# Moving the product and the running maximum within VectorE's round of a segment-softmax stage

### Which function is being tuned?

```python
q = (x @ Wq + bq).reshape(N, heads, C)
k = (x @ Wk + bk).reshape(N, heads, C)
v = (x @ Wv + bv).reshape(N, heads, C)
e = (edge_attr @ We).reshape(E, heads, C)
key_e = k[src] + e
alpha = jnp.sum(q[dst] * key_e, axis=-1) / jnp.sqrt(jnp.asarray(C, x.dtype))
m = jax.ops.segment_max(alpha, dst, num_segments=N)
p = jnp.exp(alpha - m[dst])
denom = jax.ops.segment_sum(p, dst, num_segments=N)
w = p / (denom[dst] + 1e-16)
msg = (v[src] + e) * w[..., None]
agg = jax.ops.segment_sum(msg.reshape(E, heads * C), dst, num_segments=N).reshape(N, heads, C)
```

### Which lines change?

In VectorE's round the product with the query moves from behind the peak to behind `ends`. The update of the running maximum (`fresh`) moves ahead of the second half of the sum's update (`summed`), directly behind the peak, and `drop` moves ahead of the reduction to `alpha`, which becomes the round's last instruction. The operations, their tiles and their waits stay as they are.

The order before, by what is written: key and value sum, message, scan, ends, shown, rescaled, peak, prod, summed, fresh, alpha, drop. After: key and value sum, message, scan, ends, prod, shown, rescaled, peak, fresh, summed, drop, alpha.

```diff
                     V.tensor_tensor(out=ends[:, ended % SMALL], in0=prefixT[bank].rearrange("p (j h) -> p j h", j=J),
                                     in1=last.to_broadcast([P, J, H + 1]), op=ALU.mult).then_inc(E["ends"].sem, 1)
+                if has(multiplied, ITEMS):
+                    E["query"].wait(dve, multiplied)
+                    E["kv"].wait(dve, multiplied)
+                    E["alpha"].wait(dve, multiplied - 1)
+                    V.tensor_tensor(out=prod[:], in0=key(multiplied), in1=ps_q[multiplied % 2][:], op=ALU.mult)                     .then_inc(E["prod"].sem, 1)
...
                 if has(raised, ITEMS):
                     E["shown"].wait(dve, raised)
                     V.tensor_reduce(peak[:, raised % 2], shown[:, raised % 2].rearrange("p j h -> p h j"), AX.X, ALU.max)                     .then_inc(E["peak"].sem, 1)
-                if has(multiplied, ITEMS):
-                    E["query"].wait(dve, multiplied)
-                    E["kv"].wait(dve, multiplied)
-                    E["alpha"].wait(dve, multiplied - 1)
-                    V.tensor_tensor(out=prod[:], in0=key(multiplied), in1=ps_q[multiplied % 2][:], op=ALU.mult)                     .then_inc(E["prod"].sem, 1)
+                if has(raised, ITEMS):
+                    kept = g.run_max[:, ds(tile_max_of.at(raised), 1), 0:H].rearrange("p t h -> p (t h)")
+                    E["peak"].wait(dve, raised)
+                    E["kept_max"].wait(dve, raised - 1)
+                    V.tensor_tensor(out=fresh[:, raised % FRESH], in0=peak[:, raised % 2], in1=kept, op=ALU.max)                     .then_inc(E["fresh_max"].sem, 1)
                 if has(summed, ITEMS):
                     E["rescaled"].wait(dve, summed)
                     flat = sums.rearrange("p t c -> p (t c)")
                     V.tensor_tensor(out=flat, in0=flat, in1=partial[bank], op=ALU.add)                     .then_inc(E["summed"].sem, 1)
                 if has(raised, ITEMS):
-                    kept = g.run_max[:, ds(tile_max_of.at(raised), 1), 0:H].rearrange("p t h -> p (t h)")
-                    E["peak"].wait(dve, raised)
-                    E["kept_max"].wait(dve, raised - 1)
-                    V.tensor_tensor(out=fresh[:, raised % FRESH], in0=peak[:, raised % 2], in1=kept, op=ALU.max)                     .then_inc(E["fresh_max"].sem, 1)
+                    E["fresh_max"].wait(dve, raised)
+                    E["factor"].wait(dve, raised - 2)
+                    V.tensor_tensor(out=drop[:, raised % 2], in0=kept, in1=fresh[:, raised % FRESH], op=ALU.subtract)                     .then_inc(E["drop"].sem, 1)
                 if has(multiplied, ITEMS):
                     E["prod"].wait(dve, multiplied)
                     V.tensor_reduce(alpha[:, multiplied % ALPHAS, :, 0:H],
                                     prod[:].rearrange("p j (h c) -> p j h c", h=H), AX.X, ALU.add)                     .then_inc(E["alpha"].sem, 1)
-                if has(raised, ITEMS):
-                    E["fresh_max"].wait(dve, raised)
-                    E["factor"].wait(dve, raised - 2)
-                    V.tensor_tensor(out=drop[:, raised % 2], in0=kept, in1=fresh[:, raised % FRESH], op=ALU.subtract)                     .then_inc(E["drop"].sem, 1)
```

### Where does the old version spend its time?

One profiled execution on the slowest core, in us unless ns is written; L12 is line 12 of the kernel. 1 busy time (PEld: TensorE's weight loads), 2 busy tenths in 40 slices (PEclk: granted clock), 3 DMA queues, 4 the chain that ended last, 5 costly groups with the idle time before them and its releaser, 6 DMA issues. The chain is left out here.

```text
span 7133.0 us, 172653 instructions
## 1 busy us (share of the span) xinstructions
PE 5709.2 (80%) x39803; PEld 4501.8 (63%) x39803; DVE 4515.9 (63%) x12911; ACT 3367.2 (47%) x8069; POOL 4765.7 (67%) x4738
## 2 busy tenths in 40 slices
PE   3688888889766567777777777776889999999997
PEld 2677777778764366666666666673555555666666
DVE  4344445555567677788889999994444555555554
ACT  2334444445444445555556666662334444444442
POOL 0677777777773277777777777752777777777760
PEclk7787888899887666777778888987999999999999
DMA  2455555666543666666667776756444555555552
GB/s 78 125 142 144 150 150 156 157 165 168 133 92 103 201 183 185 189 188 191 193 195 200 207 207 198 211 156 178 108 110 112 116 118 119 122 123 121 123 117 63
DMA packets 1111078, 1069.51 MB, mean 150 GB/s; under 512 B 399272, under 2 KB 882780, under 8 KB 1110068
## 3 DMA queue, kind: packets, MB, share of 16 engines
q1 hardware_dynamic: 934900, 646.58, 33.2%
q0 software_dynamic: 175168, 411.90, 23.5%
HBM read 892.39 MB, written 165.49 MB: 148 GB/s over the span
## 5 line engine op out<-in xcount | busy, mean ns | idle before, releaser
L792 POOL DMA_INDIRECT ring_multi<-kv_rows,src_cols x1564 | 1767.4, 1130 | 604.7 <-issue 488.1
L1153 POOL DMA_INDIRECT ring_pool<-pool_rows,src_cols x1564 | 1477.9, 945 | 659.6 <-issue 472.9
L1153 POOL DMA_INDIRECT ring_single<-h_rows,src_cols x1564 | 1479.1, 946 | 562.7 <-issue 470.2
L993 PE MATMUL ps_q_multi<-query_multi,onehotT_multi 128*128 128x128 bf16 x5856 | 514.1, 252 | 670.6 <-DVE prod_multi L922 668.5
L993 PEld LDWEIGHTS ps_q_multi<-query_multi,onehotT_multi 128*128 128x128 bf16 x5856 | 432.2, 114 | 762.2 <-issue 757.3
L1316 ACT ACTIVATE row_single<-ring_single 128x512 f32 x488 | 308.3, 632 | 1148.0 <-POOLq L1144 686.2
L1316 ACT ACTIVATE row_pool<-ring_pool 128x520 f32 x488 | 309.1, 633 | 1142.2 <-POOLq L1144 1131.1
L871 DVE TENSOR_TENSOR x_rows<-ring_multi,term_multi 128x1024 f32<-128x1024 f32 x488 | 595.5, 1220 | 331.7 <-POOLq L783 319.2
L1233 DVE CUSTOM_DVE_ANT_0 masked_single<-mask_single,ps_s_single,start_single 128x512 f32<-128x512 bf16 x488 | 364.8, 748 | 499.4 <-PE ps_s_single L1264 451.9
L982 PE MATMUL ps_d_multi<-message_multi,onehot 128*128 128x136 f32 x3904 | 678.9, 329 | 0.1
L982 PEld LDWEIGHTS ps_d_multi<-message_multi,onehot 128*128 128x128 f32 x3904 | 632.5, 238 | 0.8 <-issue 0.2
(11 more groups left out here) (222 smaller groups left out, 12163.9 us busy)
## 6 DMA issues: line engine op xcount, KB each, us to landing
term_multi<-edge_terms SPq DMA_DIRECT2D x488, 256.0 KB
edge_terms<-edge_term SPq DMA_DIRECT2D x391, 256.0 KB
dst_pool<-in_dst_rows SPq DMA_DIRECT2D x488, 128.0 KB
dst_multi<-in_dst_rows SPq DMA_DIRECT2D x488, 128.0 KB
dst_single<-in_dst_rows SPq DMA_DIRECT2D x488, 128.0 KB
query_multi<-query_parts SPq DMA_DIRECT2D x488, 96.0 KB
cols<-query_cols SPq DMA_DIRECT2D x488, 64.0 KB
ring_pool<-pool_rows,src_cols POOLq DMA_INDIRECT x1564
```

The source lines that it names most:

```text
L792: pool.indirect_dma_start(out=ring[:, u, j, :], out_offset=None, in_=g.kv_rows, in_offset=bass.IndirectOffsetOnAxis(ap=g.src_cols[:, c:c + ...
L993: i = T_.matmul(ps_q[n % 2][:, j], onehotT[:, n % TURNED, j], query[:, n % QB, k], start=(k == 0), stop=(k == 2))
L1153: pool.indirect_dma_start(out=ring[:, u, j, :], out_offset=None, in_=rows, in_offset=bass.IndirectOffsetOnAxis(ap=g.src_cols[:, c:c + 1], ...
```

### How fast was the old version?

| | |
|---|---|
| median of 3 runs | 7121.64 us (7113.13 to 7134.77) |
| profiled execution, its own time | 7134.77 us |
| its span | 7133.0 us |
| granted TensorE clock, mean | 0.861 |
| busy: PE, DVE, ACT, POOL | 5709.2, 4515.9, 3367.2, 4765.7 us |
| `multi_stage` gathers (POOL, 1564) | 1767.4 us busy |
| product `prod_multi` (DVE, 488) | 326.8 us, 670 ns each |
| `fresh_multi`, `peak_multi` (DVE, 488 each) | 74.7 us, 93.6 us |

### What was predicted before the run?

VectorE and POOL's gathers were taken to bound the eight-head edge stage together. About 27 us added late, more than half absorbed, gave 7121.6 + 10 = 7131 us, range 7110 to 7154.

### Faster or slower?

The kernel now needs 0.8% more time.

The changed kernel took 7182.32 us (median of 4 runs, 7181.11 to 7182.78) against 7127.64 us for the kernel before (median of 4). The ratio is 1.008, with a 95% interval of 1.0063 to 1.0096: slower by 55 us, clear of the noise though under 2%. The profiled execution was shorter than these four, 7166.77 us with a span of 7165.0 us, and the one before was longer than its median, so the two traces differ by 32 us and not by 55.

What follows compares the result with a forecast made beforehand.

Steps and rivals of the forecast that it cites:

- Where the change acts: Only the eight-head edge stage, about 2600 to 4790 us, POOL's gathers and VectorE neck and neck; early VectorE swallows anything.
- The earlier product is worth nothing to TensorE: TensorE gets VectorE's product 0.65 us earlier, but its 301.5 us wait for it is slack.
- the product's leaving: Product moved from behind the peak: it gets no dependent neighbour in its new place, so no cost was counted.
- The new dependent neighbours, peak and running maximum: In VectorE's round, fresh_max directly behind the peak it reads can't overlap it: 0.12 us an item.
- How much is absorbed: Of 27 us in the late, tight part, VectorE's remaining waits for blocks take up more than half; 10 us stay.
- the same sum: About 229 items in the tight late part, at an estimated 0.12 us each: 27 us.
- The gathers' meeting with VectorE: POOL's gathers might run faster by meeting VectorE's large operations differently; given little, as message and key sum stay; faster 0.06.

### Why the prediction missed the loss

The forecast was 7131 us, within 7110 to 7154, so next to no change. The change made the kernel slower by 0.8%, 7182.32 against 7127.64 us. The main cause is that the running maximum now stands directly behind the peak that it reads, and that its address in run_max is made by register operations behind the wait for that peak. VectorE's sequencer, which reads the engine's instructions in order, does them only once the peak has ended, and VectorE stands idle in the meantime: 155.8 us over 486 of the 488 items, 0.32 us in each. With only the wait moved behind these register operations, order and data unchanged, the idle time fell to 0.03 us, an item late in the stage from 4.51 to 4.59 us down to 4.31, and the kernel took 7108.63 us, ratio 0.9981 to the kernel before (0.9967 to 0.9996). About half of that gain is shorter gathers (1733.7 us in place of 1772.1), which the idle time doesn't explain.

- **Where the change acts: right.** The forecast was that POOL's gathers and VectorE run neck and neck, and that early stretches swallow extra work of VectorE. Between 2800 and 3000 us VectorE issued 449 instructions before and after. Between 3800 and 4600 us it issued 2098 in place of 2186.
- **The earlier product is worth nothing to TensorE: right, but its old place was worth something.** The forecast had the product 0.65 us earlier; measured from the key and value sum it is 0.43 us (median start 2.15 us behind it in place of 2.58). TensorE's waits for the product fell from 668.5 to 559.7 us, and nothing came of it. The forecast put the product's leaving at no cost. With the product alone moved the item took 4.38 us in place of 4.13 and the kernel 7153.6 us, since the product had stood as cover between the peak and the running maximum.
- **The new dependent neighbours, peak and running maximum: the right place, but a term left out.** This is the step that failed. It was put at 0.12 us an item, as the price of two dependent neighbours that don't overlap, from two spans in a row in the drain (the running maximum, `fresh_multi`, to `drop_multi`, 0.20 us apart). Drop reads the same slice as the running maximum, whose address had just been made, so this pair has no register operations. The item grew by 0.38 to 0.46 us (4.13 to 4.51 or 4.59): 0.28 us of register operations behind the wait, about 0.11 us for the pair itself, as forecast, and in the longer items 0.07 us between the running maximum and the sum's update behind it, whose cause is open. The forecast had nothing for the 0.28 us. The drain of the kernel before had held the right pair. There the sum's update alone stood between them:

```profile
4806.26 0.20 DVE L917 TENSOR_REDUCE peak_multi<-shown_multi 128x8 f32<-128x32 f32 x1
4806.37 0.29 DVE L926 TENSOR_TENSOR acc<-acc,ps_d_multi 128x136 f32 x1
```

  The running maximum started at 4806.77 us, 0.31 us after the peak's end at 4806.46, though the update between them was over at 4806.66. It was the same 0.3 us, of which the update hid 0.2.
- **How much is absorbed: missed with it.** The forecast was that more than half of 27 us would vanish in VectorE's late waits for blocks. With the longer items the same sum reads 229 items times 0.46 = 105 us, less the 45.7 + 2.9 us that VectorE waited late (3800 to 4780 us), or 57 us; with the median of 0.40 us it reads 43. The kernel lost 55. VectorE's late waits for blocks fell to 1.1 us: all slack used up. The loss reaches the end through the ring of slots that POOL fills and VectorE frees: POOL waited 76.5 us for slots, 1.5 before, got back 40.1 of them in shorter waits for landed rows (72.1 to 32.0) and 9.2 in issue, and its gathers took 4.7 us more. That sums to 30 us, of the 32 us by which the two profiled spans differ.
- **The gathers' meeting with VectorE: named only as a way to a gain, and given too little.** In this change it happened to come out even (1767.4 and 1772.1 us of gathers): more gathers started within 0.4 us behind a key and value sum, 264 in place of 69, but none was held until the first half of the sum's update, where 61 had been. In other orders it was the largest term. With the product put back between the peak and the running maximum, VectorE's item was 4.12 us again, and the kernel took 7255.15 us, because the gathers grew to 1898.2 us. With 0.20 us of spare work more in each round that kernel took 7187.07 us. So the agreement of 57 and 55 us is partly luck: the kernel before with 0.46 us of plain extra work in each round lost 123 us.

The Trainium skill, page "Perfetto Trace Analysis", section "Sequencer Loop", has an engine instruction pushed into a queue, where it waits for its semaphores, while a control instruction is executed by the sequencer itself. The same page of the Trainium skill, section "Sequencer-only Instruction (DRAIN, etc)", has the sequencer fetch the next one only when that is done. The traces agree: with the wait ahead of the register operations the first of them started 0.04 us after the peak's end, at 4704.084 against 4704.046 us; with the wait on the running maximum itself the last of them ended at 4407.143 us, ahead of the peak's end at 4407.206.

What stays open: why a caught gather is held in one item until the message is over and in another, in the same order, until the first half of the sum's update is (1.97 us in the kernel before, 2.46 with the product put back, both started within 0.2 us behind the key and value sum); and why the order with the running maximum ahead of the sum's update and alpha last has 215 gathers held that long at an item of 4.12 us when the kernel before, at the same length, has 61.

### What carries over to other kernels?

Before moving an instruction behind the one that it reads, look whether its operand has an address made at run time, and where its wait stands: register operations behind the wait were paid in full here, 0.28 us an item, and those ahead of it were covered by whatever was under way. Price a new pair of neighbours from a pair of the same kind, address arithmetic included. Where POOL's gathers and VectorE's large sums share a loop, a reordering also shifts their meeting: the gathers' total went from 34 us less to 131 us more than before here, so keep it beside the time of every variant.

### What did the runs show of the hardware?

- The three sequencer instructions of one run-time address take 0.23 us from the first's start to the last's end where nothing else is under way (45, 45 and 81 ns, with about 30 ns between), and the instruction that uses it starts 0.05 us later.
- An indirect gather of POOL takes about 945 ns by itself, the same when a key and value sum of 1.22 us starts inside it (but for 3 of 333, 2.7 us), and up to 2.6 us when it starts behind one. A gather that is caught ends about 0.22 us behind the end of the message or 0.10 us behind that of the first half of the sum's update; both, like the key and value sum, read two SBUF tiles. The Trainium skill, page "SBUF — State Buffer", section "SBUF: two separate sides", has a VectorE instruction with two SBUF inputs and a GpSimd instruction that reads SBUF lock a shared pair of ports: whichever starts first keeps it for its whole length, and the other stands. The gather takes its indices from SBUF (`src_cols`), and the traces agree where it comes second. Where it comes first they don't: the sum starts inside it, 0.47 us behind its start at 4408.06 us in the kernel before, and keeps its 1.22 us.
- More work can be faster: 0.20 us added to each of 488 rounds took the kernel with the product put back from 7255.15 to 7187.07 us, from 132 to 53 us above the kernel before on the same chip.
